# One signal per half of an LSTM step, raised by a drain of TensorE, in place of one signal per PSUM bank

## The chip, the cores and the metric

The kernel runs on one core of a Trainium2 chip. The metric is device time in microseconds (us); lower is better. The engines are PE (TensorE), ACT (ScalarE), DVE (VectorE), POOL (GpSimd) and SP (SyncE, which only issues transfers here). PEld is the weight load of PE, and a q behind an engine's name means its sequencer, which fetches its instructions, does the loop and register work and raises or awaits semaphores.

## What is computed

A graph network on 512 nodes with 128 features: two SAGE convolutions whose neighbours are summed up by an LSTM over 33 neighbours of each node, a layer norm, then a relational graph convolution and a second layer norm. The part that matters is the LSTM; each convolution runs it once.

```python
def step(carry, x_t):
    h, c = carry
    g = x_t @ wih.T + h @ whh.T + b
    i, f, gg, o = jnp.split(g, 4, axis=-1)
    c = sigmoid(f) * c + sigmoid(i) * tanh(gg)
    h = sigmoid(o) * tanh(c)
    return ((h, c), None)
```

Step t of the scan takes x_t, the features of every node's t-th neighbour; h and c go from one step to the next, so the 33 steps of a layer are a chain.

## The kernel before, in words

**Layout.** States and gates lie turned: 128 hidden units on the partitions, nodes along the free axis. The 512 nodes are cut into two halves of 256 (h = 0 and 1), which are independent within a layer. The tile `gates` takes four PSUM banks: for each half bank 0 holds the gates i and f (256 columns each) and bank 1 the gates g and o.

**The part that comes from the input.** x @ wih.T + b is made once per layer for all 512 nodes, split into a 16-bit high and low part, and stored as the table `gate_table` in device memory. For every later step POOL gathers the rows of that table by neighbour number: four indirect transfers a step (line 349), one per block of 128 nodes, into `rows`, which has 16 slots, so four steps. From the fifth step on POOL waits until the gates of the step four earlier are read (line 347). PE turns the rows with a scaled identity straight into the gates' banks (`input_part`, line 749: 8 matmuls of 128 columns for a bank, 32 for a step).

**The part that comes from the state.** `products` (line 758) adds whh times h: for a bank four matmuls of 256 columns with the high part of h (`h_hi` times the high and low part of whh), then two with its low part (`h_lo`). A step has 24 of them.

**The order on PE in a step** (lines 764 to 782). For each half: wait for its rows (line 768 and the wait behind it), wait that the step before's i and f are read (`if_ready`), input part of bank 0, wait that g and o are read (`o_ready`), input part of bank 1. Then for each half: wait for `h_hi`, high products of bank 0, wait for `h_lo`, low products of bank 0, whose last matmul raises `gates0`; then the products of bank 1, whose last matmul raises `gates1`.

**What follows a signal.** ACT has one written order in a step (lines 421 to 430): `h_hi` of half 1 from the step before (line 388), i and f of half 0 (`act_if`, line 392, which waits for `gates0`), g of half 0 (`act_g`, line 396, which waits for `gates1`), o of half 0 (line 399), the same i, f and g for half 1, tanh of half 0's cell (line 384), o of half 1, `h_hi` of half 0, tanh of half 1's cell. DVE has f times c, i times g, their sum, the new h (line 549) and the low part `h_lo` (line 554). `h_hi` and `h_lo` release the products of the next step.

**The loops.** Each layer has 33 steps. Step 0 has its own code (`step0_gates`, lines 710 to 722), where the input rows come from a one-hot matmul. The other 32 steps are 8 turns of a loop with four steps each, on PE, ACT and DVE (`Fori`, line 763 on PE); POOL's gathers are written out without a loop. Between the layers the table of layer 1 is made, and after the layers come the norm and the edge stage (lines 847 to 889), which the change does not touch.

Of the kernel before, what the change touches and what calls it, by code (L numbers as in the profile page):

```python
# [33 lines left out]
P = 128  # L34
H_SCALE = 2.0 ** 8
W_SCALE = 2.0 ** 7
G_SCALE = H_SCALE * W_SCALE
# [9 lines left out]
def build_program(nc, x, src, rel, turned_x, src_by_step, step_columns, src_cols, rel_cols, dst_cols, norm_cols,  # L47
# [3 lines left out]
    T = E // N  # L51
    NR = rgcn_w.shape[0]
    K = N // P
    G = 4 * C
    HN = N // 2
# [28 lines left out]
    with ExitStack() as ctx:  # L84
# [6 lines left out]
        def pair(name):  # L91
            return [sem(f"{name}_{h}") for h in range(2)]
# [127 lines left out]
        table_stored = sem("table_stored")  # L220

        rows_in = [sem(f"rows_in{s}") for s in range(SLOTS)]
        gates0 = pair("gates0")
        gates1 = pair("gates1")
        if_ready = pair("if_ready")
        g_ready = pair("g_ready")
        o_ready = pair("o_ready")
# [138 lines left out]
        @block.scalar  # L366
        def _(act):
            act.dma_start(wihT[0][:, :], turned_wih[0]).then_inc(wih_loaded[0], 16)
            act.dma_start(bias_in[:, 0, 1, :], bhh[0].rearrange("(a g) -> a g", a=1)).then_inc(bias_loaded[0], 16)
            act.preload_act_table(ACT.Sigmoid)  # L370

            def table_parts(l):

                if l == 1:
                    act.wait_ge(table_stored, 16 * K)
                for k in range(K):
                    act.wait_ge(projected, l * K + k + 1)
                    act.activation(table_sb[:, k, 0, :], table_bank[l][k], ACT.Copy).then_inc(table_hi, 1)

            table_parts(0)  # L380

            def tanh_of_cell(h, counted):
                act.wait_ge(c_ready[h], counted)
                act.activation(tanh_c[:, h, :], cell[:, h, :], ACT.Tanh).then_inc(tanh_ready[h], 1)  # L384

            def high_of_h(h, counted):
                act.wait_ge(h_full_ready[h], counted)
                act.activation(h_hi[:, h, :], h_full[:, h, :], ACT.Copy).then_inc(h_hi_ready[h], 1)  # L388

            def gates_i_f(h, counted, scale):  # L390
                act.wait_ge(gates0[h], counted)
                act.activation(act_if[:, h, :], gates[:, h, 0, :], ACT.Sigmoid, scale=scale).then_inc(if_ready[h], 1)  # L392

            def gate_g(h, counted, scale):
                act.wait_ge(gates1[h], counted)
                act.activation(act_g[:, h, :], gates[:, h, 1, 0:HN], ACT.Tanh, scale=scale).then_inc(g_ready[h], 1)  # L396

            def gate_o(h, scale):
                act.activation(act_o[:, h, :], gates[:, h, 1, HN:], ACT.Sigmoid, scale=scale).then_inc(o_ready[h], 1)

            for l in range(2):

                gates_i_f(0, l * T + 1, 1.0)
                gate_g(0, l * T + 1, 1.0)
                gate_o(0, 1.0)
                tanh_of_cell(0, l * T + 1)
                high_of_h(0, l * T + 1)
                if l == 0:
                    act.wait_ge(lin_loaded, 16)
                    for a, scale in enumerate((1 / H_SCALE, 1.0) * 2):  # L410
                        act.activation(linT[:, a, :], lin_in[:, a, :], ACT.Copy, scale=scale).then_inc(lin_ready, 1)
                gates_i_f(1, l * T + 1, 1.0)
                gate_g(1, l * T + 1, 1.0)
                gate_o(1, 1.0)
                tanh_of_cell(1, l * T + 1)


                with act.Fori(0, IT) as i:
                    for j in range(UN):
                        now = i * UN + (l * T + j + 2)  # L420
                        high_of_h(1, i * UN + (l * T + j + 1))
                        gates_i_f(0, now, 1 / G_SCALE)
                        gate_g(0, now, 1 / G_SCALE)
                        gate_o(0, 1 / G_SCALE)
                        gates_i_f(1, now, 1 / G_SCALE)
                        gate_g(1, now, 1 / G_SCALE)
                        tanh_of_cell(0, now)
                        gate_o(1, 1 / G_SCALE)
                        high_of_h(0, now)
                        tanh_of_cell(1, now)  # L430

                def sage_relu(h):
                    act.wait_ge(sage_done, h + 1)
                    act.activation(h1T[:, h * HN:(h + 1) * HN], work[:, 2, h * HN:(h + 1) * HN], ACT.Relu,
                                   bias=bl1_col[:, :]).then_inc(h1T_ready, 1)

                if l == 0:
                    act.wait_ge(bl_loaded, 32)
                    sage_relu(0)
                    sage_relu(1)  # L440
                    table_parts(1)

            act.preload_act_table(ACT.Sqrt)

            def norm_std(which):
                act.wait_ge(ln, which * (2 * K + 4) + 2 * K + 3)
                act.activation(std[:, :], var_eps[:, :], ACT.Sqrt).then_inc(ln_std, 1)

            norm_std(0)
            for k in range(K):  # L450
                act.wait_ge(x2_turned, k + 1)
                act.activation(x2T[:, k * P:(k + 1) * P], work[:, k, 0:P], ACT.Copy).then_inc(x2T_ready, 1)
            for k in range(0, K, 2):
                act.wait_ge(msg_projected, k + 1)
                if k >= 2:
                    act.wait_ge(msg_taken, k)
                act.activation(table2_sb[:, k, :], gate_bank[k][:, 0:NR * C], ACT.Copy).then_inc(msg_taken, 1)
            for k in range(K):
                act.wait_ge(msg_taken, k + 1)
                act.activation(table2_hi[:, k, :], table2_sb[:, k, :], ACT.Copy).then_inc(table2_hi_ready, 1)  # L460

            def message_hi(slot, column, tile):
                act.activation(msg_hi[:, slot, :], unscaled(*tile), ACT.Copy,  # L463
                               scale=norm_edges[:, column]).then_inc(msg_hi_ready, 1)

            for n in range(FIRST):
                act.wait_ge(pe_gathered, n + 1)
                message_hi(MS + n, slice(n, n + 1), (True, n))
            with act.Fori(0, ET) as i:
                for m, (by_pe, n) in enumerate(order):  # L470
                    if by_pe:
                        act.wait_ge(pe_gathered, i * NPE + (FIRST + n + 1))
                    else:
                        act.wait_ge(edge_rows_in[n], i * 16 + 16)

                    act.wait_ge(msg_free, i * NM + (FIRST + m + 1))
                    message_hi(m % MS, edge_column(i, m), (by_pe, n))


            act.wait_ge(msg_free, TILES + MS)  # L480
            for h in range(2):
                act.activation(aggT[:, h * HN:(h + 1) * HN], work[:, 1, h * HN:(h + 1) * HN], ACT.Relu
                               ).then_inc(aggT_ready, 1)
            norm_std(1)
            store_half(act, 1)
# [205 lines left out]
        def _(pe):  # L691
# [18 lines left out]
            def step0_gates(l, h, blocks):  # L710

                for k in blocks:
                    for b in range(2):
                        for q, gate in enumerate(BANKS[b]):
                            for part in range(2):
                                mm = pe.matmul(gates[:, h, b, q * HN:(q + 1) * HN],
                                               table_sb[:, k, part, gate * P:(gate + 1) * P],
                                               src0_onehot[:, k, h * HN:(h + 1) * HN],
                                               start=(k == 0 and q == 0 and part == 0),
                                               stop=(k == K - 1 and q == 1 and part == 1), skip_group_check=True)  # L720
                        if k == K - 1:
                            mm.then_inc((gates0, gates1)[b][h], 1)

            pe.wait_ge(x_loaded, 16)
            pe.wait_ge(wih_loaded[0], 16)
# [15 lines left out]
            for l in range(2):  # L741
# [21 lines left out]
                with pe.Fori(0, IT) as i:  # L763
                    for j in range(UN):
# [9 lines left out]
                        for h in range(2):  # L774

                            split = i * UN + (l * (T - 1) + j + 1) if h else before
                            pe.wait_ge(h_hi_ready[h], split)
                            products(h, 0, (hi, lo), h_hi)
                            pe.wait_ge(h_lo_ready[h], split)
                            products(h, 0, (hi,), h_lo, True).then_inc(gates0[h], 1)  # L780
                            products(h, 1, (hi, lo), h_hi)
                            products(h, 1, (hi,), h_lo, True).then_inc(gates1[h], 1)

                def sage_node_major(h):

# [155 lines left out]
```

## Time and profile before

| | us |
|---|---|
| median of 3 runs | 518.43 (517.39 to 518.69) |
| the profiled execution | 516.43 |
| its span, first to last instruction | 514.6 |
| LSTM steps 1 to 32 of layer 0 | about 21 to 189 |
| LSTM steps 1 to 32 of layer 1 | about 204 to 372 |
| edge stage and last norm | about 372 to 514.6 |

The span lies 1.8 us under the execution's own time, and that execution 2.0 us under the median. PE's busy time counts each matmul from its start to a modelled end; as matmuls overlap in the array, the distance between two starts (0.11 us for 256 columns) is shorter than one matmul's own time (0.27 us). "issue" in a chain or a wait is time for which the profile names no releaser.

### The profile page before, as it was taken

How to read it: one execution, taken by the hardware profiler on the slowest of the kernel's cores; microseconds unless marked ns; L12 is line 12 of the kernel's file. 1: busy time of each engine (PE TensorE's matmuls, PEld its weight loads, DVE VectorE, ACT ScalarE, POOL GpSimd, SP SyncE). 2: the span in 40 equal slices, each digit the busy share in tenths (PEclk: the TensorE clock that was granted, in tenths of full speed). 3: DMA queues.
4: the chain of work that ended last, by engine and by line, in shares of the span. 5: the costliest groups of instructions: out<-in, count | busy, mean ns of one | idle time of the engine just before them, and what ended most of it. 6: DMA issues, size and time to landing. Idle time of an engine off the chain costs nothing.

```text
span 514.6 us, 13752 instructions
## 1 busy us (share of the span) xinstructions
PE 463.0 (90%) x4950; PEld 365.5 (71%) x4950; DVE 393.4 (76%) x1105; ACT 320.1 (62%) x820; POOL 344.6 (67%) x361
## 2 busy tenths in 40 slices
PE   7789989879999899998989898989999899999994
PEld 3678878758888767788878787878766555555552
DVE  5568777748887766487777777777879888888986
ACT  2377878758878774487777777777833343333332
POOL 1677777777777703777777777777217777777771
PEclk9899999989999999799999999999999999999998
DMA  6767777787777714777777777777312222222121
GB/s 209 203 202 206 205 205 204 207 294 200 203 202 206 203 42 158 208 204 198 209 206 201 208 203 199 211 198 208 85 68 53 55 54 51 51 51 56 51 51 36
DMA packets 30091, 80.60 MB, mean 157 GB/s; under 512 B 6702, under 2 KB 10231, under 8 KB 30075
## 3 DMA queue, kind: packets, MB, share of 16 engines
q0 software_dynamic: 23552, 73.42, 50.4%
q1 hardware_dynamic: 6104, 6.58, 3.9%
q10 hardware_dynamic: 418, 0.40, 0.2%
q8 instruction: 8, 0.13, 0.1%
q14 instruction: 9, 0.07, 0.0%
HBM read 77.22 MB, written 3.15 MB: 156 GB/s over the span
## 4 chain that ended last, share of the span: by engine, by line
PE 53%; POOL 16%; issue 12%; DMA 10%; DVE 5%; ACT 2%; DVEq 0%; SPq 0%; ACTq 0%; POOLq 0%
PE gates L758 25%; PE gates L749 18%; POOL rows L349 13%; DMA edge_rows<-msg_table,msg_index 6%; PE gates L858 3%; POOL edge_rows L361 3%; PE work L868 2%; PE work L871 2%; DMA rows<-gate_table,src_steps 2%; ACT msg_hi L463 1%; DVE msg_lo L661 1%; DMA gate_table<-table_sb 1%; PE work L699 1%; DVE rows L657 1%; DMA bias_in<-in_L_gnn_conv_bih 1%
## 5 line engine op out<-in xcount | busy, mean ns | idle before, releaser
L349 POOL DMA_INDIRECT rows<-gate_table,src_steps x256 | 251.7, 983 | 109.5 <-issue 77.4
L749 PE MATMUL gates<-ident_scaled,rows 128*128 128x128 f16 x2048 | 134.8, 221 | 35.6 <-issue 32.2
L749 PEld LDWEIGHTS gates<-ident_scaled,rows 128*128 128x128 f16 x2048 | 122.0, 99 | 45.6 <-issue 43.0
L758 PE MATMUL gates<-h_hi,whh_hi 128*128 128x256 f16 x512 | 128.0, 276 | 0.0
L758 PE MATMUL gates<-h_hi,whh_lo 128*128 128x256 f16 x512 | 127.7, 276 | 0.0
L361 POOL DMA_INDIRECT edge_rows<-msg_table,msg_index x96 | 91.4, 952 | 48.8 <-DMA msg_table<-table_sb 19.9
L392 ACT ACTIVATE act_if<-gates 128x512 f32<-128x512 f32 x132 | 78.6, 595 | 36.9 <-PE gates L758 30.6
L758 PE MATMUL gates<-h_lo,whh_hi 128*128 128x256 f16 x512 | 99.4, 276 | 0.0
L554 DVE TENSOR_TENSOR h_lo<-h_full,h_hi 128x256 f16<-128x256 f32 x130 | 55.3, 426 | 40.3 <-ACT h_hi L388 31.0
L388 ACT ACTIVATE h_hi<-h_full 128x256 f16<-128x256 f32 x130 | 54.2, 417 | 48.5 <-DVE h_full L549 48.5
L589 DVE TENSOR_TENSOR prod_fc<-act_if,cell 128x256 f32<-128x256 f32 x128 | 54.4, 425 | 38.7 <-ACT act_if L392 37.7
L463 ACT ACTIVATE msg_hi<-edge_rows,norm_edges 128x128 f16<-128x128 f32 x96 | 38.1, 401 | 66.9 <-DMA edge_rows<-msg_table,msg_index 57.0
L591 DVE TENSOR_TENSOR prod_ig<-act_if,act_g 128x256 f32<-128x256 f32 x128 | 54.6, 427 | 3.2 <-ACT act_g L396 1.5
L549 DVE SCALAR_TENSOR_TENSOR h_full<-act_o,tanh_c 128x256 f32<-128x256 f32 x132 | 55.2, 418 | 1.4 <-ACT tanh_c L384 1.4
L758 PEld LDWEIGHTS gates<-h_hi,whh_hi 128*128 128x128 f16 x512 | 50.8, 99 | 7.3
L384 ACT ACTIVATE tanh_c<-cell 128x256 f32<-128x256 f32 x132 | 54.5, 413 | 2.0 <-DVE cell L560 2.0
L597 DVE TENSOR_TENSOR cell<-prod_ig,prod_fc 128x256 f32<-128x256 f32 x128 | 53.9, 421 | 2.2
L396 ACT ACTIVATE act_g<-gates 128x256 f32<-128x256 f32 x132 | 50.5, 382 | 8.0 <-PE gates L758 1.7
L868 PE MATMUL work<-rows,msg_hi 128*128 128x512 f16 x132 | 50.3, 381 | 5.5 <-ACT msg_hi L463 2.1
L758 PEld LDWEIGHTS gates<-h_lo,whh_hi 128*128 128x128 f16 x512 | 49.3, 99 | 8.1
L758 PEld LDWEIGHTS gates<-h_hi,whh_lo 128*128 128x128 f16 x512 | 50.8, 99 | 5.6
L858 PE MATMUL gates<-table_hi,code_onehot 128*128 128x128 f16 x432 | 51.9, 219 | 0.2
(96 smaller groups left out, 531.9 us busy)
## 6 DMA issues: line engine op xcount, KB each, us to landing
rows<-gate_table,src_steps POOLq DMA_INDIRECT x256, 3.7
gate_table<-table_sb SPq DMA_DIRECT2D x8, 256.0 KB, 2.3
edge_rows<-msg_table,msg_index POOLq DMA_INDIRECT x96, 2.5
code<-code_table SPq DMA_DIRECT2D x9, 128.0 KB, 5.4
msg_table<-table_sb SPq DMA_DIRECT2D x4, 192.0 KB, 1.8
whhT<-turned_whh SPq DMA_DIRECT2D x2, 256.0 KB, 5.3
wihT<-turned_wih ACTq DMA_DIRECT2D x1, 256.0 KB, 3.5
xT<-turned_x SPq DMA_DIRECT2D x1, 256.0 KB, 3.3
```

The source lines that it names most:

```text
L349: pool.indirect_dma_start(rows[:, j * K + k, :, :].rearrange("p a g -> p (a g)"), None, gate_table[l], bass.IndirectOffsetOnAxis(src_steps ...
L361: pool.indirect_dma_start(edge_rows[:, n, :], None, msg_rows, bass.IndirectOffsetOnAxis(msg_index[:, i * NG + n:i * NG + n + 1], axis=0)). ...
L384: act.activation(tanh_c[:, h, :], cell[:, h, :], ACT.Tanh).then_inc(tanh_ready[h], 1)
L392: act.activation(act_if[:, h, :], gates[:, h, 0, :], ACT.Sigmoid, scale=scale).then_inc(if_ready[h], 1)
L549: dve.scalar_tensor_tensor(h_full[:, h, :], act_o[:, h, :], H_SCALE, tanh_c[:, h, :], op0=ALU.mult, op1=ALU.mult).then_inc(h_full_ready[h], 1)
L554: dve.tensor_tensor(h_lo[:, h, :], h_full[:, h, :], h_hi[:, h, :], ALU.subtract).then_inc(h_lo_ready[h], 1)
L589: dve.tensor_tensor(prod_fc[:, h, :], act_if[:, h, HN:], cell[:, h, :], ALU.mult)
L591: dve.tensor_tensor(prod_ig[:, h, :], act_if[:, h, 0:HN], act_g[:, h, :], ALU.mult).then_inc(ig_ready[h], 1)
L749: mm = pe.matmul(gates[:, h, b, q * HN + k * P:q * HN + (k + 1) * P], rows[:, j * K + 2 * h + k, part, gate * P:(gate + 1) * P], ident_sca ...
L758: mm = pe.matmul(gates[:, h, b, q * HN:(q + 1) * HN], w[:, gate * P:(gate + 1) * P], state[:, h, :], start=False, stop=last and q == 1, sk ...
L858: mm = pe.matmul(gate_bank[n % 4][:, 0:C], code_onehot[:, buffer, b, n % BATCH * P:(n % BATCH + 1) * P], table[:, k, r * C:(r + 1) * C], s ...
L868: pe.matmul(work[:, 1, :], msg_hi[:, slot, :], dst_onehot[slot], start=False, stop=False, skip_group_check=True)
```

## The change

The two pairs of semaphores `gates0` and `gates1` become one pair, `gates_all`. In step 0 and in every later step PE gives all products of a half, bank 0 and bank 1, without raising anything, and then a `drain` instruction that raises `gates_all` of that half. In the loop the high products of both banks come first, then the wait for `h_lo`, then the low products of both banks. ACT waits for `gates_all` ahead of i and f, and no longer waits ahead of g.

```diff
-        gates0 = pair("gates0")
-        gates1 = pair("gates1")
+        gates_all = pair("gates_all")
...
             def gates_i_f(h, counted, scale):
-                act.wait_ge(gates0[h], counted)
+                act.wait_ge(gates_all[h], counted)
...
-            def gate_g(h, counted, scale):
-                act.wait_ge(gates1[h], counted)
+            def gate_g(h, scale):
...
-                        if k == K - 1:
-                            mm.then_inc((gates0, gates1)[b][h], 1)
+                    if k == K - 1:
+                        pe.drain().then_inc(gates_all[h], 1)
...
                             products(h, 0, (hi, lo), h_hi)
+                            products(h, 1, (hi, lo), h_hi)
                             pe.wait_ge(h_lo_ready[h], split)
-                            products(h, 0, (hi,), h_lo, True).then_inc(gates0[h], 1)
-                            products(h, 1, (hi, lo), h_hi)
-                            products(h, 1, (hi,), h_lo, True).then_inc(gates1[h], 1)
+                            products(h, 0, (hi,), h_lo, True)
+                            products(h, 1, (hi,), h_lo, True)
+                            pe.drain().then_inc(gates_all[h], 1)
```

## Rows read from the trace of the kernel before

**Rows 1.** The page's busy time of each engine, share of span, instructions.
```profile
PE 463.0 (90%) x4950; PEld 365.5 (71%) x4950; DVE 393.4 (76%) x1105; ACT 320.1 (62%) x820; POOL 344.6 (67%) x361
```

**Rows 2.** The page's chain that ended last, by engine.
```profile
PE 53%; POOL 16%; issue 12%; DMA 10%; DVE 5%; ACT 2%; DVEq 0%; SPq 0%; ACTq 0%; POOLq 0%
```

**Rows 3.** The same chain cut to 40 to 60 us, shares by line.
```profile
by line: POOL rows L349 83.5%; issue 24.4%
```

**Rows 4.** POOL's groups, 239 to 365 us: count, busy, mean ns, idle, releaser.
```profile
L349 POOL DMA_INDIRECT rows<-gate_table,src_steps x97 | 95.1, 980 | 29.6 <-issue 29.6
```

**Rows 5.** Chain pieces of one layer-1 step: start us, us, what.
```profile
293.76 0.59 issue
294.35 1.05 PE gates L749 x16
295.41 2.62 PE gates L758 x24
```

**Rows 6.** ACT's act_if, layer 0 from step 3, layer 1 from step 2.
```profile
L392 ACT ACTIVATE act_if<-gates x60: 578/597/601, 36.9 to 186.5; 128x512 f32<-128x512 f32 x60
...
L392 ACT ACTIVATE act_if<-gates x62: 578/597/600, 216.4 to 369.4; 128x512 f32<-128x512 f32 x62
```

**Rows 7.** Timeline of the step at 290 us: start us, us, engine line operation.
```profile
290.08 0.27 PE L758 MATMUL gates<-h_hi,whh_hi 128*128 128x256 f16 x1
...
290.94 0.60 ACT L392 ACTIVATE act_if<-gates 128x512 f32<-128x512 f32 x1 [0.30 <-PE gates L758]
...
291.17 0.38 PE L758 MATMUL gates<-h_lo,whh_hi 128*128 128x256 f16 x2
...
291.59 0.38 ACT L396 ACTIVATE act_g<-gates 128x256 f32<-128x256 f32 x1
...
292.25 0.60 ACT L392 ACTIVATE act_if<-gates 128x512 f32<-128x512 f32 x1
...
295.24 0.27 PE L758 MATMUL gates<-h_hi,whh_hi 128*128 128x256 f16 x1
```

**Rows 8.** Timeline of the step at 125 us, the same columns.
```profile
125.44 0.28 PE L758 MATMUL gates<-h_hi,whh_hi 128*128 128x256 f16 x1
...
126.54 0.58 ACT L392 ACTIVATE act_if<-gates 128x512 f32<-128x512 f32 x1
...
127.02 0.37 ACT L396 ACTIVATE act_g<-gates 128x256 f32<-128x256 f32 x1
...
127.64 0.60 ACT L392 ACTIVATE act_if<-gates 128x512 f32<-128x512 f32 x1
...
128.30 0.38 ACT L396 ACTIVATE act_g<-gates 128x256 f32<-128x256 f32 x1
...
129.51 0.42 ACT L388 ACTIVATE h_hi<-h_full 128x256 f16<-128x256 f32 x1 [0.25 <-DVE h_full L549]
...
129.98 0.28 PE L758 MATMUL gates<-h_hi,whh_hi 128*128 128x256 f16 x1
...
130.75 0.42 ACT L388 ACTIVATE h_hi<-h_full 128x256 f16<-128x256 f32 x1 [0.49 <-DVE h_full L549]
```

**Rows 9.** PE's last matmuls (timeline) and its closing drain (one line: ns, start).
```profile
507.85 0.71 PE L893 MATMUL work<-ident,aggT 128*128 128x128 f32 x4 [0.47 <-ACT aggT L482]
...
L84 PEldq DRAIN  x1: 488/488/488, 508.1 to 508.1; - x1
```

**Rows 10.** PE's loop bookkeeping at line 763, ns min/median/max.
```profile
L763 PEldq FUSED_REGOPS  x16: 50/50/50, 18.3 to 348.1; - x16
L763 PEldq ALU_OP  x16: 32/32/32, 42.3 to 368.3; - x16
L763 PEldq COMPARE_BRANCH  x16: 76/208/231, 42.4 to 368.4; - x16
```

**Rows 11.** The chain at 98 to 112 us.
```profile
100.84 6.64 DMA rows<-gate_table,src_steps
```

**Rows 12.** Busy time by stretch, layer 1's steps: PE, PEld, DVE, ACT, POOL, clock.
```profile
239.00:369.00 130.00, 115.64 (x1416) 105.09 (x1415) 100.00 (x252) 100.59 (x253) 95.07 (x97) 1.00 0.70 199
```

More of the change, by code:

```diff
@@ L403, in _ @@
                 gates_i_f(0, l * T + 1, 1.0)
-                gate_g(0, l * T + 1, 1.0)
+                gate_g(0, 1.0)
                 gate_o(0, 1.0)
@@ L412, in _ @@
                 gates_i_f(1, l * T + 1, 1.0)
-                gate_g(1, l * T + 1, 1.0)
+                gate_g(1, 1.0)
                 gate_o(1, 1.0)
@@ L422, in _ @@
                         gates_i_f(0, now, 1 / G_SCALE)
-                        gate_g(0, now, 1 / G_SCALE)
+                        gate_g(0, 1 / G_SCALE)
                         gate_o(0, 1 / G_SCALE)
                         gates_i_f(1, now, 1 / G_SCALE)
-                        gate_g(1, now, 1 / G_SCALE)
+                        gate_g(1, 1 / G_SCALE)
                         tanh_of_cell(0, now)
@@ L715, in step0_gates @@
                             for part in range(2):
[L716 to L720, printed above, removed]
-                        if k == K - 1:
-                            mm.then_inc((gates0, gates1)[b][h], 1)
+                                pe.matmul(gates[:, h, b, q * HN:(q + 1) * HN],
+                                          table_sb[:, k, part, gate * P:(gate + 1) * P],
+                                          src0_onehot[:, k, h * HN:(h + 1) * HN],
+                                          start=(k == 0 and q == 0 and part == 0),
+                                          stop=(k == K - 1 and q == 1 and part == 1), skip_group_check=True)
+                    if k == K - 1:
+                        pe.drain().then_inc(gates_all[h], 1)
             pe.wait_ge(x_loaded, 16)
```

## The prediction

> **What bounds the kernel now.** I read the page first. PE is busy for 90% of the span [rows 1], and the chain that ended last gives PE 53% and POOL 16% [rows 2]; that alone would make PE the bound. It is not, in most LSTM steps. The chain cut to 40 to 60 us consists of POOL's gathers and the 0.30 us between them [rows 3]. In layer 1 the same stream runs without any other wait: 97 gathers in 95.1 + 29.6 us [rows 4], 1.286 us each, and four a step make **5.14 us a step**. The pieces of a later step show how it holds PE: 0.59 us of idle without a named releaser, then the input part of half 1, then the products [rows 5]; what PE waits for there are the rows of half 1. The starts of i and f say the same over a whole layer. In layer 0, 60 of them lie between 36.9 and 186.5 [rows 6]; less the 1.31 us from half 0 to half 1 of one step [rows 7], 29 steps take 148.3 us, 5.11 each. In layer 1, 62 lie between 216.4 and 369.4, so 30 steps take 151.7 us, 5.06 each.
>
> Next: how fast could a step be if rows were there? One transfer of layer 0 took 6.64 us to land [rows 11], and the steps behind it, whose rows were ready, ran at the pace of PE, ACT and DVE: products started at 125.44 and again at 129.98 [rows 8], **4.54 us**. So the chain from one step's products to the next has about 0.6 us to spare under the gathers. The question is whether the change takes more than that.
>
> **What the change removes.** One semaphore increment and one ACT wait per half. ACT's g ran 0.04 us behind the modelled end of its bank's last matmul (291.17 + 0.11 + 0.27 = 291.55, then 291.59) [rows 7]; that wait ended nothing beyond what PE itself set, and its removal is worth nothing on its own. The low products move behind the high ones of both banks, so `h_lo` is needed 0.44 us later than now; it is just in time now, so this gains slack, no time.
>
> **What it adds, on the chain of a step.** Let s be the start of half 0's products, and count with the spacing 2.62/24 = 0.109 us [rows 5] and 0.27 us for one matmul [rows 7].
>
> 1. *First signal.* Now i and f of half 0 start 0.86 us after s (290.08 to 290.94) [rows 7]. After: the twelfth matmul starts 1.20 after s and ends at 1.47; then the drain. What a drain costs is seen once: PE's closing one started at 508.1, took 0.488 and so ended at 508.6, where the last matmul's modelled end is 507.85 + 0.71 = 508.56 [rows 9]. It therefore lasted about 0.05 us beyond the matmul. Bounds: nothing beyond the matmul below, and its whole 0.488 us above. I take 0.05, as it was issued while matmuls still ran, which is the case here. With 0.04 for the signal, i and f start at **s + 1.56**, 0.70 later than now.
> 2. *The gap between the halves.* Now half 1's products follow at 0.109 us. Behind a drain they start after 1.20 + 0.27 + 0.05 and a restart. For the restart I take 0.05, the distance from the end of `h_hi` to the first matmul that it releases (129.51 + 0.42 to 129.98) [rows 8]; nothing is the lower bound, 0.2 an upper estimate, the branch of rows 10. Half 1 starts at s + 1.57 instead of s + 1.31. `h_hi` of half 1 does not hold it: it ended 1.19 after s in the fast step (131.17 against 129.98) [rows 8].
> 3. *Second signal.* Another 1.56: i and f of half 1 start at **s + 3.13**. ACT would be free earlier, since g now needs no wait and follows i and f by 0.48 (126.54 to 127.02) [rows 8].
> 4. *From there to the next products.* In the fast step 2.34 us (127.64 to 129.98), in which g of half 1 came 0.66 behind i and f, held by its bank, instead of 0.48 [rows 8]. Between 2.34 and 2.16 I take 2.25, as DVE's chain behind i and f gives back only part of those 0.18.
>
> So the step takes 3.13 + 2.25 = **5.38 us**.
>
> 5. *PE's own path.* The second drain ends at s + 3.09; 32 input matmuls take twice 0.89 to 1.05 [rows 5], with waits some 1.9, so PE is done by 5.0 and does not decide. Every fourth step the loop's bookkeeping, which now runs ahead while the matmuls of the step are queued, has to follow the drain: 0.03 + 0.21 + 0.05 us of execution [rows 10] plus fetching, for which no row stands; I double it to 0.6 as an estimate. About 0.4 of it lies in the slack, 0.2 shows: **0.05 us a step** on average, between 0 and 0.15.
>
> Step: 5.43 us against 5.14 for the gathers. The cover that hid the chain is used up, so rows become ready early and POOL stops being the bound.
>
> **The sum.** Layer 0: 29 × 5.43 = 157.5 against 148.3, and the first of them starts 0.7 later as its signal does: +9.9. Layer 1: 30 × 5.43 = 162.9 against 151.7, and 0.7: +11.9. Together +21.8 us. The late transfer [rows 11] then costs no more than now, since by step 17 PE runs some 4 us behind the gathers. The drains of step 0 lie beside the first rows' flight and cost nothing; if those rows came sooner, about 0.3 us a layer. No transfer moves on SP, and POOL's gathers keep their places: its wait for slots starts to hold only near four steps' lead, and then rows are early. The sum against the profiled execution is 516.43 + 21.8 = 538.2; the median of the runs is 2.0 higher, so I forecast 518.43 + 21.8 = **540.2 us**.
>
> **A rule beside the rows.** The one drain in the trace ended with the matmuls, but a single row does not prove that it waited for them. The Trainium skill, "PSUM — Partial Sum Buffer", section "Engine vs sequencer instructions", says that a drain waits for the engine to go fully idle, and that an increment otherwise belongs on the matmul. By that rule the bubble between the halves is certain and the sum stands; without it the time would be that of the first rival.
>
> **Rivals.**
> *The drain holds nothing up (not slower).* If the sequencer lets the next half's matmuls follow at 0.109 us and the signal comes as a matmul's does, i and f start at s + 1.51 and s + 2.82, and the step takes 5.07. That is below 5.14, the gathers stay the bound, and only the later signals of each layer's last step show: 2 × 0.65 = 1.3 us, 519.7. It decides as soon as the two drains and the bookkeeping together put less than 0.07 us on the step. For it: the closing drain shows next to nothing beyond the matmuls [rows 9]. Against it: matmuls overlap by 0.16 us, and any instruction that waits for an empty array loses that overlap.
> *The drain is dear.* If each costs 0.2 us more, behind the matmuls or in the restart, both lie on the chain: 0.4 × 59 = 23.6 more, 563.8. With the whole 0.488 us it would be +0.88 a step, 592. Against it are rows 9.
> *The clock falls.* More gaps on PE might cost it its full clock. In layer 1 PE kept 1.00 with 115.64 of 130 us busy and a gap of about 0.6 us in each step [rows 12, 5]; the new gaps are shorter and more. At half clock the two times twelve spacings on the chain would double, 2.6 us a step more, and 59 steps would put the time near 694. I give it 2%.
>
> **How the numbers follow.** A change of 0.3% (1.6 us) is about what can be told from none. The chances: forecast with its bounds, step 5.23 to 5.83, 80%; a dearer drain or a lower clock, 8%; a lighter slowdown, step 5.15 to 5.23, 3%; no change, 6%; faster 3%, for a gain that I do not see. The low bound of the forecast: both drains end with the matmul and restart at once, 0.2 a step less, 540.2 - 11.8 = 528.4; the high one is 563.8. The range 528 to 564 leaves out 2 in 10. Slower 91%, same 6%, faster 3%.
>
> **What would show it right or wrong.** Right: i and f start 1.5 to 1.6 us after the first product and half 1's i and f another 1.55 to 1.6 later; half 1's first product comes 0.35 to 0.4 behind the last of half 0; steps of 5.3 to 5.6 us in both layers with no wait for rows, and PE waiting for `h_hi`; edge stage unchanged. Wrong: steps still 5.14 with PE waiting for rows (first rival), a gap between halves of 0.6 or more (second), or a clock under 0.9 in the steps (third). A step of 5.4 whose products start behind the input part, not behind `h_hi`, would make the bookkeeping the missed term.

## The result, and the profile after

The changed kernel takes **538.16 us** (median of 10 runs, 535.78 to 540.46) against 518.25 us for the kernel before (10 runs): 1.0388 of its time, with a 95% interval from 1.0356 to 1.0421. It is 19.9 us slower; the forecast was 540.2, so 21.8 slower.

The page of the changed kernel, from an execution of 542.18 us (the last section comes back to its time): the chain that ended last by engine and by line, and two groups of instructions (count, busy, mean ns, idle before and its releaser). Line 391 is now i and f, 756 the products, 747 the input part, 348 the gathers, 781 the drain.

```profile
PE 17%; PEld 17%; DVE 13%; issue 13%; PEldq 12%; DMA 11%; ACT 10%; POOL 6%; DVEq 0%; ACTq 0%; SPq 0%; POOLq 0%
PEld gates L756 12%; PEldq L781 11%; DMA edge_rows<-msg_table,msg_index 7%; PE gates L756 6%; POOL edge_rows L360 5%; PEld gates L747 5%; ACT act_if L391 4%; ACT h_hi L387 4%; PE gates L747 4%; DVE prod_fc L587 3%; DVE h_full L547 3%; DVE prod_ig L589 3%; POOL rows L348 2%; PE gates L857 1%; ACT msg_hi L461 1%
L348 POOL DMA_INDIRECT rows<-gate_table,src_steps x256 | 251.8, 984 | 126.1 <-issue 71.0
L391 ACT ACTIVATE act_if<-gates 128x512 f32<-128x512 f32 x132 | 78.8, 597 | 72.8 <-PEq L781 64.8
```

The chain is another one [rows 2]. POOL fell from 16% to 6%, with the same 256 gathers at 984 ns each against 983, and DVE, ACT and the drain's line took the place: a chain that goes round from the products through ACT and DVE to the next products.

The starts of i and f in layer 0 from step 2 and in layer 1 from step 2, to be held against [rows 6]:

```profile
L391 ACT ACTIVATE act_if<-gates x62: 597/597/599, 35.4 to 199.4; 128x512 f32<-128x512 f32 x62
...
L391 ACT ACTIVATE act_if<-gates x62: 597/597/598, 230.4 to 395.3; 128x512 f32<-128x512 f32 x62
```

Less the 1.56 us between the halves, 30 steps take 162.4 and 163.3 us, **5.41 and 5.44 us a step** against 5.11 and 5.06.

One step, from PE's and ACT's timelines:

```profile
294.31 0.28 PE L756 MATMUL gates<-h_hi,whh_hi 128*128 128x256 f16 x1
...
295.19 0.60 PE L756 MATMUL gates<-h_lo,whh_hi 128*128 128x256 f16 x4
295.88 0.28 PE L756 MATMUL gates<-h_hi,whh_hi 128*128 128x256 f16 x1
...
297.68 1.96 PE L747 MATMUL gates<-ident_scaled,rows 128*128 128x128 f16 x32 [0.32 <-issue]
299.67 0.28 PE L756 MATMUL gates<-h_hi,whh_hi 128*128 128x256 f16 x1
```

```profile
295.85 0.60 ACT L391 ACTIVATE act_if<-gates 128x512 f32<-128x512 f32 x1 [0.35 <-PEq L781]
296.35 0.38 ACT L394 ACTIVATE act_g<-gates 128x256 f32<-128x256 f32 x1
...
297.41 0.60 ACT L391 ACTIVATE act_if<-gates 128x512 f32<-128x512 f32 x1 [0.41 <-PEq L781]
297.91 0.38 ACT L394 ACTIVATE act_g<-gates 128x256 f32<-128x256 f32 x1
...
299.19 0.42 ACT L387 ACTIVATE h_hi<-h_full 128x256 f16<-128x256 f32 x1 [0.33 <-DVE h_full L547]
```

Counted from 294.31: i and f of half 0 after 1.54 us, half 1's products after 1.57, its i and f after 3.10, the next products after 5.36, 0.06 behind the end of `h_hi` that they waited for. No wait for rows is left: all 32 matmuls of the input part run in one piece, where before PE stood 0.59 us in the middle of them [rows 5].

Every fourth step is another case. PE's timeline at a loop turn, and pieces of the chain cut to 306 to 312 us:

```profile
307.45 0.60 PE L756 MATMUL gates<-h_lo,whh_hi 128*128 128x256 f16 x4
308.88 1.96 PE L747 MATMUL gates<-ident_scaled,rows 128*128 128x128 f16 x32 [0.84 <-issue]
310.68 0.27 PE L756 MATMUL gates<-h_hi,whh_hi 128*128 128x256 f16 x1
...
312.38 0.28 PE L756 MATMUL gates<-h_hi,whh_hi 128*128 128x256 f16 x1 [0.22 <-issue]
```

```profile
308.17 0.03 PEldq L761
308.20 0.06 issue
308.27 0.21 PEldq L761
308.47 0.10 issue
...
308.69 0.05 PEldq L766
308.74 0.06 issue
...
308.88 1.79 PEld gates L747 x32
```

Behind the drain PE's sequencer goes through the loop's count, branch and registers (line 761) and the first waits one by one, 0.03 us for the count and 0.21 for the branch, with 0.06 and 0.10 behind them, and so on to 308.88. The input part starts 0.84 us behind the products in place of 0.32, and the next products follow the input part at once: at the turn PE's own path sets the step. In the kernel before, the sequencer did this while queued matmuls still ran. The branch of one turn, and the chain around it:

```profile
L763 PEldq COMPARE_BRANCH  x1: 207/207/207, 127.3 to 127.3; - x1
```
```profile
125.49 2.77 PE gates L758 x24
128.26 1.79 PE gates L749 x32
```

The branch at 127.3 us lies among the products, and the input part follows them without a gap.

### The profile page after: what moved, and what is told of

The parts are those of the page before. It is cut to its first block, busy times and chain, and to the rows that moved or that the text cites. A ratio compares the mean times of both kernels' runs of the same rounds, so it can differ in the third digit from the quotient of the medians.

```text
span 540.4 us, 13884 instructions
## 1 busy us (share of the span) xinstructions
PE 486.3 (90%) x4950; PEld 354.7 (66%) x4950; DVE 387.7 (72%) x1105; ACT 310.1 (57%) x820; POOL 344.7 (64%) x361
## 4 chain that ended last, share of the span: by engine, by line
PE 17%; PEld 17%; DVE 13%; issue 13%; PEldq 12%; DMA 11%; ACT 10%; POOL 6%; DVEq 0%; ACTq 0%; SPq 0%; POOLq 0%
PEld gates L756 12%; PEldq L781 11%; DMA edge_rows<-msg_table,msg_index 7%; PE gates L756 6%; POOL edge_rows L360 5%; PEld gates L747 5%; ACT act_if L391 4%; ACT h_hi L387 4%; PE gates L747 4%; DVE prod_fc L587 3%; DVE h_full L547 3%; DVE prod_ig L589 3%; POOL rows L348 2%; PE gates L857 1%; ACT msg_hi L461 1%
## 5 line engine op out<-in xcount | busy, mean ns | idle before, releaser
L747 PE MATMUL gates<-ident_scaled,rows 128*128 128x128 f16 x2048 | 126.9, 220 | 30.7 <-issue 29.3
L747 PEld LDWEIGHTS gates<-ident_scaled,rows 128*128 128x128 f16 x2048 | 115.5, 98 | 49.3 <-issue 49.3
L756 PE MATMUL gates<-h_hi,whh_hi 128*128 128x256 f16 x512 | 120.5, 276 | 7.0 <-issue 1.8
L756 PE MATMUL gates<-h_hi,whh_lo 128*128 128x256 f16 x512 | 119.5, 274 | 0.0
L587 DVE TENSOR_TENSOR prod_fc<-act_if,cell 128x256 f32<-128x256 f32 x128 | 56.2, 439 | 68.2 <-ACT act_if L391 68.2
L756 PE MATMUL gates<-h_lo,whh_hi 128*128 128x256 f16 x512 | 77.3, 274 | 0.0
L589 DVE TENSOR_TENSOR prod_ig<-act_if,act_g 128x256 f32<-128x256 f32 x128 | 53.5, 418 | 0.0
L857 PE MATMUL gates<-table_lo,code_onehot 128*128 128x128 f16 x432 | 51.9, 219 | 0.0
```

Source lines behind the costliest of these rows:

```text
L587: dve.tensor_tensor(prod_fc[:, h, :], act_if[:, h, HN:], cell[:, h, :], ALU.mult)
L589: dve.tensor_tensor(prod_ig[:, h, :], act_if[:, h, 0:HN], act_g[:, h, :], ALU.mult).then_inc(ig_ready[h], 1)
L747: mm = pe.matmul(gates[:, h, b, q * HN + k * P:q * HN + (k + 1) * P], rows[:, j * K + 2 * h + k, part, gate * P:(gate + 1) * P], ident_sca ...
L756: mm = pe.matmul(gates[:, h, b, q * HN:(q + 1) * HN], w[:, gate * P:(gate + 1) * P], state[:, h, :], start=False, stop=last and q == 1, sk ...
L857: mm = pe.matmul(gate_bank[n % 4][:, 0:C], code_onehot[:, buffer, b, n % BATCH * P:(n % BATCH + 1) * P], table[:, k, r * C:(r + 1) * C], s ...
```

## The experiments

All ratios are against runs of the kernel before on the same chip. The steps are those of layer 1, worked out as above from 62 starts of i and f in each run's trace.

**1. The signal on the last matmul instead of the drain.**

```diff
-                            products(h, 1, (hi,), h_lo, True)
-                            pe.drain().then_inc(gates_all[h], 1)
+                            last = products(h, 1, (hi,), h_lo, True)
+                            (pe.drain() if h in () else last).then_inc(gates_all[h], 1)
```
`h in ()` is never true, so the last matmul signals (the same in step 0). Expected: 

> The changed kernel's order and its one signal per half, but raised by the last matmul of the half in place of the drain. My theory (the drain's wait for an empty array is what lifts the step over the gathers' 5.14 us): i and f start at s + 1.51 and s + 2.82, a step needs 5.07 us, the gathers stay the bound, 519 to 521 us, PE waits for rows of half 1 as before the change. Rival (the later signal of the first bank is already enough): steps over 5.2 us without any wait for rows, 525 us or more.

Measured: 519.15 us against 517.15, ratio 1.0036 (1.0007 to 1.0065).

```profile
L391 ACT ACTIVATE act_if<-gates x62: 597/597/599, 218.5 to 371.7; 128x512 f32<-128x512 f32 x62
```

With 1.31 us between the halves that is 5.06 us a step, and the rival's 525 us are excluded. One detail was wrong: PE does not wait for rows there. Two waits of PE's timeline at 290 to 300 us name ACT:

```profile
292.18 0.62 PE L747 MATMUL gates<-ident_scaled,rows 128*128 128x128 f16 x8 [0.16 <-ACT act_o L397]
...
297.24 0.62 PE L747 MATMUL gates<-ident_scaled,rows 128*128 128x128 f16 x8 [0.15 <-ACT act_o L397]
```

So the chain, at 5.06, and the gathers, at about 5.1, are level, and the later signal by itself costs 2.0 us of the 19.9 (0.4 to 3.4 by the interval).

**2 and 3. A drain behind one half only.** `last` is the last matmul of the half; the other half is signalled by it. Step 0 is changed in the same way.

```diff
-                            pe.drain().then_inc(gates_all[h], 1)
+                            (pe.drain() if h in (0,) else last).then_inc(gates_all[h], 1)
```
(`(1,)` in run 3.) Expected of half 0: 

> The changed kernel with the drain behind half 0 alone; half 1 is signalled by its last matmul. My theory (the gap between the halves costs on the chain, the second drain only shows in the loop's return): half 1 still starts 0.26 us late, all steps take 5.32 to 5.36 without the longer step at each loop turn, so about 5 us under the changed kernel, 532 to 535 us. Rival (the second drain matters as much as the first): 527 us or less.

Expected of half 1: 

> The changed kernel with the drain behind half 1 alone; half 0 is signalled by its last matmul. My theory: without the gap between the halves three of four steps need about 5.1 us and hide under the gathers, the step with the loop's return needs about 5.5, on average 5.2: 519.5 to 525 us. Rival (each drain costs the same wherever it stands): 528 to 531 us, the middle of before and after.

Measured: half 0 534.95 us, ratio 1.0339 (1.0297 to 1.0380); half 1 525.33 us, ratio 1.0140 (1.0102 to 1.0178), against 517.15. In this order:

```profile
L391 ACT ACTIVATE act_if<-gates x62: 597/597/599, 224.4 to 386.7; 128x512 f32<-128x512 f32 x62
```
```profile
L391 ACT ACTIVATE act_if<-gates x62: 597/597/600, 224.6 to 380.4; 128x512 f32<-128x512 f32 x62
```

Steps of 5.36 and 5.15 us. The gap between the halves is the dear one, as expected: the drain behind half 0 alone brings 17.8 us. The other alone came out 0.3 us above its range. Step by step, from one start of half 0's i and f to the next, run 2 takes 5.31 us in layer 0 with nothing added at the loop's return, and run 3 takes 5.08, and 5.38 at the return. So half 1's drain shows at the return, as expected.

**4. The kernel before plus drains that signal nothing**, behind both halves of every step in the loop.

```diff
                             products(h, 1, (hi,), h_lo, True).then_inc(gates1[h], 1)
+                            pe.drain()
```
Expected: 

> The kernel before, its four signals on the last matmul of each bank, plus a drain without a signal behind each half. My theory (a drain's gap of 0.26 us between the halves fits into the 0.6 us that the gathers leave): steps need about 4.9 us, the gathers' 5.14 us stay the bound, 518 to 521 us. Rival (a drain adds its time to every step whatever bounds it): 0.26 us or more times 64, 535 us.

Measured: 531.88 us against 517.15, ratio 1.0287 (1.0245 to 1.0329). **My theory fell here**: by it the drains would hide. The chain cut to 290 to 306 us shows why:

```profile
290.63 1.96 PE gates L749 x32
292.59 1.31 PE gates L758 x12
293.90 0.11 issue
294.01 1.48 PE gates L758 x12
295.49 0.31 issue
295.80 1.96 PE gates L749 x32
...
300.65 0.78 issue
301.43 1.96 PE gates L749 x32
```

Nothing but PE is on it: 1.96 + 1.31 + 0.11 + 1.48 + 0.31 = 5.17 us, and 0.78 in place of 0.31 at a loop turn. I had counted the gap between the halves and left out the one ahead of the input part. The spare time under the gathers is also PE's, since its matmuls alone fill the 4.54 us of the fast step, and two gaps fill it.

**5. Two drains in a row, the second one signalling.**

```diff
+                            pe.drain()
                             pe.drain().then_inc(gates_all[h], 1)
```
Expected: 

> The changed kernel with a second drain right behind each drain of the loop, the second one raising the signal. My theory (a drain costs by waiting for the array, and the second finds it empty): 0.03 to 0.06 us for each, both on the chain, 4 to 7 us over the changed kernel. Rival (the instruction itself is dear, 0.2 us or more each): 23 us or more over it.

Measured: 546.36 us, ratio 1.0549 (1.0495 to 1.0602) against 518.88. Held against the changed kernel's 1.0388, the second pair costs 1.6% of 518, 8.3 us: above my 4 to 7, though by the two intervals it may be 3 us less or more, and far from the rival's 23. The drains themselves, as the view of a line gives them, first the signalling ones, then those in front (ns min/median/max):

```profile
L782 PEldq DRAIN  x128: 13/13/13, 26.3 to 397.5; - x128
```
```profile
L781 PEldq DRAIN  x128: 1040/1394/1810, 24.4 to 396.0; - x128
```

On an array that is already empty a drain executes in 13 ns. The price of one more is then its turn on the sequencer: 8.3 us over 128 drains is 0.065 us each. The trace agrees: in a regular step half 1's i and f start 1.64 us behind half 0's in place of 1.56.

**6 to 8. Half of the gathers left out**, so that POOL can't bind. One block's rows serve both blocks of a half, and the waits for the other rows go too, so what is computed is not the network's result. Run 6 is the kernel before, 7 the changed one, 8 run 1's order.

```diff
-                    for k in range(K):
+                    for k in (0, 2):
                         pool.indirect_dma_start(
...
-                            for k in (2 * h, 2 * h + 1):
+                            for k in (2 * h,):
                                 pe.wait_ge(rows_in[j * K + k], i * 16 + 16 * (l * IT + 1))
...
-                                               rows[:, j * K + 2 * h + k, part, gate * P:(gate + 1) * P],
+                                               rows[:, j * K + 2 * h, part, gate * P:(gate + 1) * P],
```
Expected of run 6: 

> The kernel before with half of the gathers of the LSTM's rows left out: for each half of the nodes one block's rows are gathered and used for both blocks. POOL then needs 2.57 us a step. My theory (the gathers bound 5.14 us, the chain itself needs 4.54): all steps at 4.53 to 4.57, 483 to 488 us. Rival (steps are bound by PE and the chain, the gathers are hidden): no change, 518 us.

Expected of run 7: 

> The changed kernel with the same half of the gathers left out. My theory (after the change the gathers no longer bound a step): the same steps of 5.33 to 5.67, 533 to 538 us. Rival (the gathers still hold part of each step): 525 us or less.

Expected of run 8: 

> One signal per half on its last matmul, no drains, with the same half of the gathers left out. It splits what the change adds to the chain. My theory: steps of 5.05 to 5.10, so the later signal alone adds 0.52 us a step and the drains 0.36; 513 to 518 us. Rival (the drains are most of it, the later signal is absorbed by ACT's other work): steps of 4.7 or less, 495 us or less.

Measured against 518.88: 476.97 us (0.9184, 0.9135 to 0.9233), 531.71 us (1.0241, 1.0187 to 1.0296), 510.67 us (0.9853, 0.9799 to 0.9906). Starts of i and f, in the order 6, 7, 8:

```profile
L392 ACT ACTIVATE act_if<-gates x62: 577/589/600, 196.1 to 333.3; 128x512 f32<-128x512 f32 x62
```
```profile
L391 ACT ACTIVATE act_if<-gates x62: 597/597/598, 220.2 to 384.2; 128x512 f32<-128x512 f32 x62
```
```profile
L391 ACT ACTIVATE act_if<-gates x62: 597/597/599, 207.4 to 360.6; 128x512 f32<-128x512 f32 x62
```

With 1.10, 1.56 and 1.31 us between the halves: **4.54, 5.41 and 5.06 us a step**. The kernel before loses its gathers' bound and 42 us; the changed one keeps its steps, and the three rivals are excluded. The chain grows by 0.52 us through the later signal and by another 0.35 through the drains. All three times came out 1.3 to 6.0 us under the ranges I gave (6, 7, 8: 483, 533, 513 at least); I put that down to the first rows of each layer, which also arrive sooner with fewer gathers. The traces bear it out: from half 0's i and f of step 0 to those of step 1 the two layers together take 18.5 us in run 6 against 24.7 before, so some 6 of the 42 us are not in the later steps.

What sets run 6's steps is ACT's and DVE's own round: no matmul is on its chain between 290 and 306 us.

```profile
by line: DVE prod_fc L589 16.9%; DVE h_full L549 15.2%; ACT act_if L392 14.7%; DVE prod_ig L591 14.5%; ACT h_hi L388 11.7%; DVE h_lo L554 10.7%; issue 9.8%; DVE cell L597 8.0%
```

**9 to 11. Taking run 4 apart.** The kernel before with the unsignalled drain behind half 0 only, behind half 1 only, and run 4 with half of the gathers left out.

```diff
                             products(h, 1, (hi,), h_lo, True).then_inc(gates1[h], 1)
+                            if h in (0,):
+                                pe.drain()
```
(`(1,)` in run 10, `(0, 1)` in run 11.) Expected: 

> The kernel before with a drain without a signal behind half 0 alone. My theory as the run with both such drains left it: they bind on PE's own path, 4.54 us of matmuls a step plus 0.26 for the gap between the halves plus 0.36 for the gap ahead of the input part, 5.16 in all and 5.65 at a loop turn, just over the gathers. With the first gap alone PE needs 4.80 and hides: 517 to 521 us, steps near 5.14 on average with a wait for rows. Rival (a drain's cost adds to every step): 524 us or more.

> The kernel before with a drain without a signal behind half 1 alone. My theory: PE needs 4.54 + 0.36, and about 0.5 more at each loop turn, 5.02 on average, still under the gathers: 517 to 522 us. Rival (a drain's cost adds to every step): 524 us or more.

> The kernel before with both drains without a signal, and with half of the gathers of the LSTM's rows left out (one block's rows used for both blocks of a half of the nodes). My theory: the steps stay at 5.16 and 5.65 us, since PE sets them and not the gathers; 522 to 527 us, the gain being in the first rows of each layer alone. Rival (the gathers held these steps): steps under 5.0, 510 us or less.

Measured against 516.57: 523.22 us (1.0106, 1.0067 to 1.0144), 519.94 us (1.0059, 1.0027 to 1.0090), 518.32 us (1.0006, 0.9976 to 1.0036). Run 10 is in its range. Run 9 lies 2.2 us over its range and 0.8 under the 524 us from which the rival was to hold, so its time alone does not decide. Its chain between 112 and 150 us, where rows are ready, holds PE's price of one gap:

```profile
116.73 1.44 PE gates L758 x12
118.17 0.11 issue
118.28 1.48 PE gates L758 x12
119.76 1.79 PE gates L749 x32
```

That is 4.82 us, the 4.80 expected. Its starts of i and f in layer 1, and below them those of run 11:

```profile
L392 ACT ACTIVATE act_if<-gates x62: 577/597/598, 217.2 to 372.6; 128x512 f32<-128x512 f32 x62
```
```profile
L392 ACT ACTIVATE act_if<-gates x62: 597/597/597, 213.5 to 371.0; 128x512 f32<-128x512 f32 x62
```

With 1.38 us between the halves run 9's steps are 5.13 on average, where the rival's 0.26 us on the 5.06 of the kernel before would give 5.32. So the rival's gap in every step, 16.6 us, is excluded, but what the 6.6 us consist of stays open. In the profiled executions run 9 is 3.3 us longer than the kernel before, and its 256 gathers are busy for 3.0 us more; why, the trace does not show.

Run 11 came out 3.7 us under its range. Its steps are 5.20 on average (1.59 us between the halves), not the 5.16 and 5.65 expected: its regular steps are 0.10 shorter than run 4's, because the gap ahead of the input part is shorter. PE's timeline there:

```profile
282.88 0.38 PE L758 MATMUL gates<-h_lo,whh_hi 128*128 128x256 f16 x2
283.47 0.73 PE L749 MATMUL gates<-ident_scaled,rows 128*128 128x128 f16 x10 [0.20 <-issue]
```

0.20 us against run 4's 0.31. With half of the gathers left out there is one wait for rows less in front of the input part; I read the 0.1 us as that instruction's turn on the sequencer: the changed kernel's chain has 0.05 + 0.06 us for such a wait (line 766 at 308.69). Steps over 5.0 without the gathers still refute the rival: PE sets them.

No version that computes the same is faster than the kernel before; the nearest is run 1 at 1.0036. What holds the kernel before are the gathers, 42 us by run 6 (6 of them ahead of step 1), which this change does not touch.

## Why the prediction came out as it did, point by point

1. **First signal.** Forecast s + 1.56, measured 1.54. The drain ends with the matmuls: i and f start 0.06 us behind the twelfth one's modelled end (295.19 + 0.60), of which the trace gives 0.02 to the drain and 0.04 to the signal; the forecast had 0.05 and 0.04. The Trainium skill ("PSUM — Partial Sum Buffer", section "Engine vs sequencer instructions") has a drain wait until the engine is fully idle. The trace agrees: the waiting drains of run 5 last 1.39 us in the median, those on an empty array 0.013.
2. **Gap between the halves.** Forecast s + 1.57, measured 1.57. Half 1's first product starts 0.35 us behind half 0's last one, where the spacing is 0.109: the drain takes 0.24 us of overlap. Runs 2 and 1 show that this gap is what costs.
3. **Second signal and the way to the next products.** Forecast 3.13 and 2.25, measured 3.10 and 2.26. The regular step is 5.36 against 5.38.
4. **Removals.** The dropped ACT wait and the earlier place of the high products were put at no gain; run 8 with both changes but no drain has 5.06 against the 5.07 forecast for that case.
5. **PE's own path: the step that was sized too small.** I had PE done by 5.0 us after s, and 0.05 us a step for the loop, between 0 and 0.15. Measured: the input part starts at s + 3.37 and takes 1.79, so PE needs 5.16, not 5.0, because the sequencer's waits ahead of it now lie open (0.32 us of idle, not 0.1). That still lies under the 5.36 of the chain, so a regular step does not show it. At a loop turn this is 0.5 more, and the step takes 5.67 (305.00 to 310.67 by the chain): there the products start behind the input part, not behind `h_hi`, the sign that I had given for the bookkeeping as the missed term. In layer 1 the first step of a turn also has a register computed between the halves, 0.22 us of idle there, which I had not seen coming. Both together add 0.05 us a step in layer 0 and 0.08 in layer 1, inside the bounds. The average of the two layers equals the forecast's 5.43 because in layer 1 this term came out larger while the regular step was 0.02 smaller; a hit as close as that is luck.
6. **The sum.** Layer 1: 163.3 against 151.7, +11.6 (forecast 11.2 and 0.7 for its start). Layer 0, 29 steps at 5.41: 157.0 against 148.3, +8.7 (forecast 9.2 and 0.7). That is 20.3; the medians differ by 19.9. The 0.7 for each layer's start is not to be told from the spread of the runs. The stages behind the LSTM are unchanged: 145.1 us from the last i and f to the end of the span, 145.2 before.
7. **The late transfer** [rows 11] is covered. There is one again (a gather that starts at 111.6 us lands 6.9 us after its end), yet between 35 and 200 us PE is never idle for more than 0.84 us ahead of an input part, which is a loop turn's share, and no step takes more than 5.67. In the kernel before PE was idle for 3.8 us there, and two steps took 8.7 and 6.1. POOL waits for slots 12 times between 239 and 369 us, 6.0 us in all, and no one waits for it.
8. **Rivals.** A drain that holds nothing up: run 1 shows what the time would have been, 1.0036. A dear drain: the gap between the halves is 0.35 us, not the 0.6 of its sign. A lower clock: in layer 1's steps the granted clock is 1.00, as before (the columns are those of [rows 12]).

```profile
239.00:369.00 130.00, 116.04 (x1332) 94.46 (x1330) 91.30 (x239) 89.81 (x239) 97.65 (x99) 1.00 0.71 199
```

The reason at the bottom stands, with one addition. The step is the largest of three paths: the gathers at 5.1 us, the chain over ACT and DVE (4.54 before, 5.06 with the later signal, 5.36 with the drains), and PE's own path (no more than 4.54 before, 5.16 with two drains, 5.65 at a loop turn). Alone, the later signal costs 2.0 us and the drains 14.7; together they cost 19.9, more than the sum, as the later signal alone still hides under the gathers.

## What to carry to other kernels

Before a signal is moved or merged, work out how much spare time the step has under what binds it, for the chain and for the engine itself: one change that takes 0.52 us out of 0.6 costs nearly nothing, the next one costs all of its size. In a stream of matmuls like this one keep the signal on the last matmul: the drain's own turn is the small part (0.065 us, run 5); it loses the overlap with the next matmul, 0.24 us here, and lays open the waits, registers and branches that the sequencer had done ahead, 0.5 us at a loop turn. Halving the supposed bound, here the gathers, is a cheap way to see the other paths by themselves.

## What the runs showed that I had not expected

- Behind a drain each short sequencer instruction costs more than it executes: 0.09 to 0.11 us for a count, a register or a wait that executes in 0.03 to 0.05 (the chain at 308 us), 0.065 for a drain of 13 ns (run 5), and 0.31 for the branch of 0.21. A loop's return costs 0.5 us on PE when no matmuls are queued to cover it.
- The profiled execution of the changed kernel took 542.18 us, 4.0 over its median. Its first projections ran at half the pace, 2.00 us for a pair where the profiled execution before has 1.05, and step 0 started 5 us later. The traces of runs 3, 6 and 11 show the same pace: in these four the first i and f start at 17.5 to 19.7 us, in the other nine at 14.4 to 15.1. The granted clock up to 16 us is given as 1.00 here and before, so the cause stays open. A start that differs by 3 to 5 us is as large as the smaller effects here, the 2.0 us of run 1 and the 3.4 of run 10, which rest on medians. The chain cut to 0 to 21 us:

```profile
7.65 2.00 PE gates L697 x2
```
